# Row maxima of an attention as three bf16 parts: one bf16 product brings them over, sixteen subtract them

## The chip, the cores and the metric

The kernel runs on one core of one Trainium2 chip. The metric is the time of one execution on the device in microseconds, the median of several runs. The core's engines are TensorE (PE, and PEld for its weight loads), VectorE (DVE), ScalarE (ACT), GpSimd (POOL) and SyncE (SP, which issues most transfers).

## The reference

The inputs are 64 batches of 128 tokens with 128 features and, for each batch, a context of 120 rows. One layer is computed: cross attention with 16 heads of depth 8, then a feed-forward part with one shared expert and 8 routed ones, of which each token takes 2. The attention is what the change touches:

```python
q = _split_heads(query @ Wq + bq)
k = _split_heads(key @ Wk + bk)
v = _split_heads(value @ Wv + bv)
logits = jnp.einsum('bhqd,bhkd->bhqk', q, k) / jnp.sqrt(jnp.asarray(DEPTH, q.dtype))
attn = jax.nn.softmax(logits, axis=-1)
ctx = jnp.einsum('bhqk,bhkd->bhqd', attn, v)
...
x = x + _L0_xattn_ref(_layernorm(x, axis=-1), ctx_1024, ctx_1024, ...)
x = x + _L0_ffn_ref(_layernorm(x, axis=-1), ...)
```

The softmax needs, for each query and head, the largest logit subtracted before the exponential.

## The kernel before

The work has two stages. The first goes over 32 pairs of batches (`pairs_of`: two at either end written out, the others in a loop of two). The second goes over tiles of 256 routed tokens with their experts' weights, and the change does not touch it. Every engine runs its own program, written out by hand in order, and they meet in semaphores; an instruction waits in its place, and what stands behind it on its engine waits too.

In the body of pair n, TensorE does the attention of pair n from the transposed scores on, the attention of pair n + 1 up to its maxima, and the shared expert of pair n - 1. Below, b0 and b1 are the two batches of a pair.

The way of the maxima, for each batch:
- `scores_of` (PE): 16 products, four heads side by side in four groups of 32 rows, give the scores with the queries on the partitions.
- `maximum` (DVE, L648): two reductions give `row_max`, 128 queries by 16 heads.
- `max_split` (POOL, L370 and L372): each maximum is split into a high part (rounded to fp32r) and the rest. They are put into `spread`, which has 512 columns: for each of the four heads of a group a block of 128, and in it the high part at column 32 g and the rest at 32 g + 16.
- `max_transposed` (PE, L992): four f32 transposes bring `spread` into PSUM, so that the queries lie along the columns.
- `maxT_out` (ACT, L460): a copy of 128 x 512 to SBUF as fp32r.
- `scores_transposed` (PE): four f32 products of 512 columns (one a group, two passes each) compute the scores again, now with the keys on the partitions, and four fp32r products with `minus_ones`, 32 rows of -1 by 120 columns, take the maxima away by accumulation.
- `exps` (ACT, L467), then `pv` (PE).

The order around the change is set by the programs of the engines. On TensorE, in the body of a pair:

```python
gate_up(b4, 1 - p, 3)
max_transposed(after, 0)
down(b4, 2)
...
x2T(n)
...
down(b4, 5)
max_transposed(after, 1)
pe.wait_ge(s["hidden_done"], STEPS * b4 + 7)
router(n)
```

Here `gate_up` and `down` are products of the shared expert (`down` at L1077), `x2T` (L1038) transposes the second norm's output, `router` makes the router's logits. On GpSimd, in the body of a pair, in this order: `norm1(n + 2)` (L344, L346), `x_and_bias` (L359), `rows_out(n - 1)` (L394: four scatters of rows by indirect transfers, after `row_to` from VectorE), `max_split(n + 1, 0)`, `norm2(n)` (L350, L352), `max_split(n + 1, 1)`, `fill_rows(n)` (L381 to L386). VectorE applies `norm2` at L683 and multiplies the shared expert's hidden values at L758. `wait_apart` is a wait as an instruction of its own, with an empty one behind it; a plain `wait_ge` goes into the instruction that follows.

Of the kernel before, what the change touches and what calls it, by code (L numbers as in the profile page):

```python
# [4 lines left out]
F32R = mybir.dt.float32r  # L5
I32 = mybir.dt.int32
U32 = mybir.dt.uint32
BF16 = mybir.dt.bfloat16
ALU = mybir.AluOpType
ACT = mybir.ActivationFunctionType  # L10
AX = mybir.AxisListType

P = 128
BATCHES, KEYS, D = 64, 120, 128
PAIRS = BATCHES // 2
HEADS, DEPTH = 16, 8
GROUPS, IN_GROUP = 4, 4
SLOT = 32
HALF_SLOT = 16
LOW_AT = 16  # L20
BANK = 512
EXPERTS, TOP = 8, 2
# [22 lines left out]
LATER = TILES_B - EXPERTS  # L45
WARM_UP, WARM_BETWEEN = 12, 14
SHAPE_CONSTS = [P, IN_GROUP, P, EXPERTS, EXPERTS, LATER, 2]
SMALL_WEIGHTS = [D, D, D, D, EXPERTS, 1, 1, 1]


def build(nc, t):
# [3 lines left out]
    with ExitStack() as ctx:  # L55
        def sb(name, shape, dt=F32):
            return ctx.enter_context(nc.sbuf_tensor(name, shape, dt))
# [4 lines left out]
        def wait_apart(eng, semaphore, value):  # L62

            eng.wait_ge(semaphore, value)
            eng.nop(nofuse=True)

        def columns(packed, widths):

            ends = [sum(widths[:n + 1]) for n in range(len(widths))]
            return [packed[:, end - width:end] for end, width in zip(ends, widths)]  # L70
# [3 lines left out]

        shape_consts = sb("shape_consts", [P, sum(SHAPE_CONSTS)])
        ident, head_mask, before32, iota8, first_row, tile_nos, token_bits = columns(shape_consts, SHAPE_CONSTS)
        tile_no, token_of = tile_nos[0:1, :], token_bits.bitcast(I32)
# [4 lines left out]
        minus_half, table_cue = sb("minus_half", [P, 2]), sb("table_cue", [P, 1])  # L82
        minus_ones32, minus_ones = sb("minus_ones32", [P, KEYS]), sb("minus_ones", [P, KEYS], F32R)
        small_weights = sb("small_weights", [D, sum(SMALL_WEIGHTS)])
# [20 lines left out]
        q_masked = [sb(f"q_masked{n}", [D, 2, IN_GROUP, P]) for n in range(2)]  # L105
# [3 lines left out]
        row_max = [sb(f"row_max{b}", [P, HEADS]) for b in range(2)]  # L109
        spread = [sb(f"spread{b}", [P, IN_GROUP * (P + 1)]) for b in range(2)]  # L110
        maxT = [sb(f"maxT{b}", [P, IN_GROUP * P], F32R) for b in range(2)]
        probsT = [sb(f"probsT{b}", [KEYS, HEADS * P]) for b in range(2)]
# [52 lines left out]
        b_max = (ring[2], ring[0])  # L165
# [9 lines left out]
            "shape_loaded", "weights_loaded", "bo_loaded", "blanks_loaded", "shared_loaded", "awake_ready", "pool_consts", "dve_consts", "v_heads_ready", "zeroed",  # L175
            "minus_ones_set", "minus_ones_ready", "bo_done", "bo_ready", "shared_high_done", "shared_low_done",
            "x_loaded0", "x_loaded1", "ctx_loaded0", "ctx_loaded1",
            "stats1_done", "aggr1_done", "var1_done", "rstd1_done", "xn_done", "x_bo_done",
            "in_k_done", "xT_ready", "q_done", "v_done", "q_ready", "k_ready", "v_ready",
            "scores_done", "max_done", "max_high_done", "max_low_done", "maxT_done", "maxT_ready",  # L180
            "scoresT_done", "probsT_ready", "pv_done", "oT_ready", "heads_done", "inv_sum_done", "o_ready",
# [151 lines left out]
        def _(pool):  # L333
# [28 lines left out]
            def max_split(n, b, first=False):  # L362

                at = spread[b][:].rearrange("p (j c) -> p j c", c=P + 1)[:, :, 0:P].rearrange("p j (g r) -> p g j r", r=SLOT)
                high, low = at[:, :, :, 0], at[:, :, :, LOW_AT]
                maxima = row_max[b][:].rearrange("p (g j) -> p g j", j=IN_GROUP)
                if not first:
                    pool.wait_ge(s["maxT_done"], 2 * n - 1 + b)
                wait_apart(pool, s["max_done"], 4 * n + 2 * b + 2)
                pool.tensor_copy(high.bitcast(F32R), maxima).then_inc(s["max_high_done"], 1)  # L370
                pool.wait_ge(s["max_high_done"], 2 * n + b + 1)
                pool.tensor_tensor(low, maxima, high, ALU.subtract).then_inc(s["max_low_done"], 1)  # L372

# [69 lines left out]
        def _(act):  # L443
# [14 lines left out]
            def maxT_out(n, b):  # L458
                act.wait_ge(s["maxT_done"], 2 * n + b + 1)
                act.activation(maxT[b][:], b_max[b][:], ACT.Copy).then_inc(s["maxT_ready"], 1)  # L460

# [106 lines left out]
            act.activation(table_cue[:], minus_half[:, 0:1], ACT.Exp)  # L568
            act.wait_ge(s["minus_ones_set"], 1)
            act.activation(minus_ones[:], minus_ones32[:], ACT.Copy).then_inc(s["minus_ones_ready"], 1)  # L570
            xT_out(0)
# [48 lines left out]
        def _(dve):  # L620
# [15 lines left out]
            def q_out(n, p):  # L636

                dve.wait_ge(s["q_done"], n + 1)
                for b in range(2):
                    dve.scalar_tensor_tensor(  # L640
                        q_masked[p][:, b, :, :], b_q[:, b * P:(b + 1) * P].unsqueeze(1).broadcast_to([D, IN_GROUP, P]), bq,
                        head_mask.unsqueeze(2).broadcast_to([D, IN_GROUP, P]), ALU.add, ALU.mult).then_inc(s["q_ready"], 1)
# [198 lines left out]

            dve.memset(minus_ones32[:], -1.0).then_inc(s["minus_ones_set"], 1)

# [7 lines left out]
            dve.wait_ge(s["shape_loaded"], 16)  # L851
            q_out(0, 0)
            dve.tensor_copy(before[:], before32).then_inc(s["dve_consts"], 1)
            dve.tensor_copy(next_row[:], first_row).then_inc(s["dve_consts"], 1)
# [93 lines left out]
        def _(pe):  # L948
            def mm(o_, l_, r_, start=True, stop=True):
                return pe.matmul(o_, l_, r_, start=start, stop=stop)  # L950

            def group_rows(g):
                return slice(g * SLOT, (g + 1) * SLOT)
# [35 lines left out]
            def max_transposed(n, b):  # L989
                pe.wait_ge(s["max_low_done"], 2 * n + b + 1)  # L990
                for j in range(IN_GROUP):
                    last = pe.transpose(b_max[b][:, j * P:(j + 1) * P], spread[b][:, j * P:(j + 1) * P], ident)  # L992
                last.then_inc(s["maxT_done"], 1)

            def scores_transposed(n, p, b):

                pe.wait_ge(s["maxT_ready"], 2 * n + b + 1)
                for g in range(GROUPS):
                    mm(score_bank[g][0:KEYS, :], kT[p][group_rows(g), b * KEYS:(b + 1) * KEYS],
                       q_masked[p][group_rows(g), b, :, :].rearrange("e j q -> e (j q)"), stop=False)  # L1000
                for g in range(GROUPS):
                    last = mm(score_bank[g][0:KEYS, :], minus_ones[group_rows(g), :], maxT[b][group_rows(g), :], start=False)
                last.then_inc(s["scoresT_done"], 1)
# [174 lines left out]
            mm(b_wo[:, 0:D], bv_wide[:], wo).then_inc(s["bo_done"], 1)  # L1178
            pe.wait_ge(s["minus_ones_ready"], 1)
            pe.wait_ge(s["max_done"], 2)  # L1180
# [134 lines left out]
```

## Time and profile before

| | |
|---|---|
| median of 3 runs | 1371.2 us (1371.16 to 1373.46) |
| the profiled execution's own time | 1371.08 us |
| its span, first to last instruction | 1369.2 us |
| busy in the span: PE | 1342.3 us, 98% |
| PEld | 1229.7 us, 90% |
| DVE | 1013.9 us, 74% |
| ACT | 824.6 us, 60% |
| POOL | 495.1 us, 36% |
| mean granted TensorE clock | 0.991 of full |

The durations below are from the profiled execution. A timeline row has the start, how long the row's instructions lasted together, the engine, the line, the operation with the tiles it writes and reads, and the count; in brackets the engine's idle time before and what ended it. A product's row starts when it goes into the array; products follow each other faster than one lasts, so distances between starts tell what each costs.

### The profile page before, as it was taken

The page shows a single profiled execution, that of the slowest core. Times are in us where ns is not written, and L with a number is a line of the kernel's source. Part 1 is how long each engine was busy: PE and PEld are TensorE (multiplying, and loading weights), DVE is VectorE, ACT ScalarE, POOL GpSimd, SP SyncE. Part 2 cuts the span into 40 slices and gives each one's busy share as a digit, 9 for nine tenths or more (in the row PEclk, how much of TensorE's full clock was granted, in tenths as well). Part 3 has the DMA queues.
Part 4 walks back from the last instruction along what each step waited for, and adds up shares of the span by engine and source line. Part 5 has one row for each costly group of instructions (what it writes and reads, how often), then busy time and mean ns, then how long its engine had stood idle before and what let it go on. Part 6 is the DMA issues. An engine that isn't in the chain of part 4 may idle for free.

```text
span 1369.2 us, 41941 instructions
## 1 busy us (share of the span) xinstructions
PE 1342.3 (98%) x14212; PEld 1229.7 (90%) x14213; DVE 1013.9 (74%) x2919; ACT 824.6 (60%) x1795; POOL 495.1 (36%) x696
## 2 busy tenths in 40 slices
PE   7999999999999999999989999999999999999997
PEld 4788888888888888888789999999999999999997
DVE  5787787787877877877677777777777777777774
ACT  3657667566576675665745556555655565555553
POOL 2343443443434434434222333333333333333333
PEclk8899999999999999999999999999999999999999
DMA  5211011010110110100076766676667666767663
GB/s 169 52 36 32 25 38 30 27 36 25 34 32 25 38 29 28 36 25 27 20 146 183 201 184 196 189 201 184 197 190 201 182 199 190 201 180 200 189 201 54
DMA packets 93617, 151.75 MB, mean 111 GB/s; under 512 B 9616, under 2 KB 72848, under 8 KB 93584
## 3 DMA queue, kind: packets, MB, share of 16 engines
q1 hardware_dynamic: 69040, 133.48, 31.8%
q0 software_dynamic: 24544, 17.84, 7.7%
q8 instruction: 20, 0.33, 0.1%
q14 instruction: 13, 0.11, 0.0%
HBM read 126.07 MB, written 25.21 MB: 110 GB/s over the span
## 4 chain that ended last, share of the span: by engine, by line
PE 95%; ACT 1%; DVE 1%; issue 1%; POOL 1%; DMA 0%; POOLq 0%; DVEq 0%; ACTq 0%
PE scores L950 39%; PE b_y L1077 18%; PE ring L950 18%; PE ring L1077 9%; PE ring L1011 5%; PE ring L992 2%; PE ring L1210 1%; PE ring L1020 1%; PE ring L1026 1%; ACT probsT L467 1%; PE ring L1038 1%; PE ring L964 0%; PE ring L958 0%; POOL routed_rows L394 0%; PE b_y L950 0%
## 5 line engine op out<-in xcount | busy, mean ns | idle before, releaser
L431 POOL DMA_INDIRECT out_rows<-weighted,rows_in x142 | 220.6, 1554 | 438.7 <-DVE weighted L921 392.1
L950 PE MATMUL scores<-x_high,up_high 128*128 128x256 f32 (+1 forms) x1080 | 351.5, 326 | 1.5 <-DVE x_low L909 1.5
L594 ACT ACTIVATE silu<-scores 128x256 f32<-128x256 f32 x497 | 190.7, 384 | 218.6 <-PE scores L950 218.5
L758 DVE TENSOR_TENSOR hiddenT<-scores,silu 128x256 f32<-128x256 f32 x504 | 212.6, 422 | 133.4 <-ACT silu L594 128.9
L950 PE MATMUL scores<-x_low,up_high 128*128 128x256 f32 (+1 forms) x1080 | 303.5, 281 | 0.0
L950 PE MATMUL scores<-x_high,up_low 128*128 128x256 f32 (+1 forms) x1080 | 303.4, 281 | 0.0
L1077 PE MATMUL b_y<-down_tile,hiddenT 128*128 128x128 f32 x1904 | 293.2, 277 | 0.0
L1077 PEld LDWEIGHTS b_y<-down_tile,hiddenT 128*128 128x128 f32 x1904 | 251.4, 190 | 17.1 <-issue 17.0
L950 PEld LDWEIGHTS scores<-x_high,up_high 128*128 128x128 f32 (+1 forms) x1080 | 203.7, 189 | 1.7 <-issue 1.7
L950 PEld LDWEIGHTS scores<-x_low,up_high 128*128 128x128 f32 (+1 forms) x1080 | 204.0, 189 | 0.0
L950 PEld LDWEIGHTS scores<-x_high,up_low 128*128 128x128 f32 (+1 forms) x1080 | 201.7, 187 | 0.0
L394 POOL DMA_INDIRECT routed_rows<-rows,row_to x128 | 127.0, 992 | 194.8 <-DVE row_to L753 162.7
L777 DVE TENSOR_TENSOR up_low<-up_raw,up_high 128x476 fp32r<-128x476 f32 (+1 forms) x284 | 185.1, 652 | 13.6
L499 ACT ACTIVATE silu<-ring 128x256 f32<-128x256 f32 x217 | 83.2, 383 | 169.1 <-PE ring L950 169.1
L513 ACT ACTIVATE up_high<-up_raw 128x476 fp32r<-128x476 f32 (+1 forms) x284 | 168.2, 592 | 0.0
L648 DVE TENSOR_REDUCE row_max<-scores 128x8 f32<-128x960 f32 x128 | 147.1, 1150 | 11.8 <-PE scores L950 11.7
L950 PE MATMUL ring<-x_high,up_high 128*128 128x256 f32 (+1 forms) x465 | 150.5, 324 | 0.0
L1077 PE MATMUL ring<-down_tile,hiddenT 128*128 128x128 f32 x980 | 149.0, 274 | 0.0
L467 ACT ACTIVATE probsT<-scores 120x1024 f32<-120x1024 f32 x128 | 127.2, 1021 | 34.8 <-PE scores L950 34.0
L758 DVE TENSOR_TENSOR hiddenT<-ring,silu 128x256 f32<-128x256 f32 x217 | 91.9, 424 | 58.1 <-ACT silu L499 50.1
L950 PE MATMUL ring<-x_high,up_low 128*128 128x256 f32 (+1 forms) x465 | 130.8, 281 | 0.0
L1077 PEld LDWEIGHTS ring<-down_tile,hiddenT 128*128 128x128 f32 x980 | 130.7, 191 | 0.0
(151 smaller groups left out, 2272.3 us busy)
## 6 DMA issues: line engine op xcount, KB each, us to landing
up_raw<-in_up_all SPq DMA_DIRECT2D x72, 949.0 KB, 5.0
down_tile<-in_down_all SPq DMA_DIRECT2D x72, 512.0 KB, 7.4
rows_in<-routed_rows SPq DMA_DIRECT2D x71, 130.0 KB, 2.7
x_in<-in_x SPq DMA_DIRECT2D x32, 128.0 KB, 2.3
out_rows<-out_tile SPq DMA_DIRECT2D x32, 128.0 KB, 1.8
ctxT<-in_ctxT SPq DMA_DIRECT2D x32, 120.0 KB, 2.0
out_rows<-weighted,rows_in POOLq DMA_INDIRECT x142, 5.0
routed_rows<-blank_rows SPq DMA_DIRECT2D x8, 260.0 KB, 6.4
```

The source lines that it names most:

```text
L394: pool.indirect_dma_start(routed[:, :], bass.IndirectOffsetOnAxis(row_to[b][k][:, 0:1], 0), rows[:, b, k, :], None).then_inc(s["scattered" ...
L431: pool.indirect_dma_start(out[:, :], bass.IndirectOffsetOnAxis(rows_in[slot][:, h, AT_TOKEN:].bitcast(I32), 0), weighted[slot % 2][:, h, : ...
L467: act.activation(probsT[b][:, columns_], scores[0:KEYS, columns_], ACT.Exp, scale=DEPTH ** -0.5)\
L499: ins = act.activation(silu[step % 4][:], bank_[:, 0:WIDE], ACT.Silu)
L513: act.activation(up_high[n][:, pieces[piece]], up_raw[n][:, pieces[piece]], ACT.Copy).then_inc(s["high_ready"], 1)
L594: ins = act.activation(silu[step % 4][:], bank_[:, 0:WIDE], ACT.Silu)
L648: dve.tensor_reduce(row_max[b][:, half * 8:(half + 1) * 8].rearrange("p (g j) -> p g j", j=IN_GROUP), banks[:, :, 0:IN_GROUP * KEYS].rearr ...
L758: ins = dve.tensor_tensor(hiddenT[step % 4][:], bank_[:, WIDE:2 * WIDE], silu[step % 4][:], ALU.mult)
L777: dve.tensor_tensor(up_low[n][:, pieces[piece]], up_raw[n][:, pieces[piece]], up_high[n][:, pieces[piece]], ALU.subtract)\
L950: return pe.matmul(o_, l_, r_, start=start, stop=stop)
L1011: last = pe.matmul(b_pv[slot_ * SLOT:(slot_ + 1) * SLOT, (2 * b + half_) * P:(2 * b + half_ + 1) * P], v_heads[p][:, b, h // 2, second * H ...
L1077: last = pe.matmul(to[:, h * D:(h + 1) * D], hidden_[:, h * P:(h + 1) * P], down[:, step * D:(step + 1) * D], start=step == 0 and h == 0, ...
```

## The change

Each maximum is split into three bf16 parts: high, middle and low, at columns 0, 8 and 16 of the 32 that its group has in `spread`, which is now one block of 128 columns in bf16. `max_split` has four operations where it had two: cast, subtraction into `max_rest`, cast, subtraction. One bf16 product with a bf16 identity (`ident_bf`) brings all 16 heads' parts over. `maxT_out` copies 128 x 128 to bf16. In `scores_transposed` the four fp32r products become sixteen bf16 ones of 128 columns: `minus_pick` holds, for each of the four heads of a group, -1 at that head's three rows and 0 elsewhere, in 120 columns. `minus_ones` and the two operations that made it go; `ident_bf` and `minus_pick` are made by VectorE ahead of the loop, from four more columns of constants.

```diff
-LOW_AT = 16
+PARTS, PART_AT = 3, 8
...
-        minus_ones32, minus_ones = sb("minus_ones32", [P, KEYS]), sb("minus_ones", [P, KEYS], F32R)
+        ident_bf, minus_pick = sb("ident_bf", [P, P], BF16), sb("minus_pick", [P, IN_GROUP, KEYS], BF16)
...
-        spread = [sb(f"spread{b}", [P, IN_GROUP * (P + 1)]) for b in range(2)]
-        maxT = [sb(f"maxT{b}", [P, IN_GROUP * P], F32R) for b in range(2)]
+        spread = [sb(f"spread{b}", [P, GROUPS, SLOT], BF16) for b in range(2)]
+        max_rest = sb("max_rest", [P, GROUPS, IN_GROUP])
+        maxT = [sb(f"maxT{b}", [P, P], BF16) for b in range(2)]
...
             def max_split(n, b, first=False):
...
-                at = spread[b][:].rearrange("p (j c) -> p j c", c=P + 1)[:, :, 0:P].rearrange("p j (g r) -> p g j r", r=SLOT)
-                high, low = at[:, :, :, 0], at[:, :, :, LOW_AT]
+                high, middle, low = (spread[b][:, :, k * PART_AT:k * PART_AT + IN_GROUP] for k in range(PARTS))
                 maxima = row_max[b][:].rearrange("p (g j) -> p g j", j=IN_GROUP)
                 if not first:
                     pool.wait_ge(s["maxT_done"], 2 * n - 1 + b)
                 wait_apart(pool, s["max_done"], 4 * n + 2 * b + 2)
-                pool.tensor_copy(high.bitcast(F32R), maxima).then_inc(s["max_high_done"], 1)
+                pool.tensor_copy(high, maxima).then_inc(s["max_high_done"], 1)
                 pool.wait_ge(s["max_high_done"], 2 * n + b + 1)
-                pool.tensor_tensor(low, maxima, high, ALU.subtract).then_inc(s["max_low_done"], 1)
+                pool.tensor_tensor(max_rest[:], maxima, high, ALU.subtract).then_inc(s["max_rest_done"], 1)
+                wait_apart(pool, s["max_rest_done"], 2 * n + b + 1)
+                pool.tensor_copy(middle, max_rest[:]).then_inc(s["max_middle_done"], 1)
+                pool.wait_ge(s["max_middle_done"], 2 * n + b + 1)
+                pool.tensor_tensor(low, max_rest[:], middle, ALU.subtract).then_inc(s["max_low_done"], 1)
...
-                act.activation(maxT[b][:], b_max[b][:], ACT.Copy).then_inc(s["maxT_ready"], 1)
+                act.activation(maxT[b][:], b_max[b][:, 0:P], ACT.Copy).then_inc(s["maxT_ready"], 1)
...
+            dve.tensor_copy(ident_bf[:], ident).then_inc(s["pick_ready"], 1)
+            dve.tensor_scalar(minus_pick[:], max_mask.unsqueeze(2).broadcast_to([P, IN_GROUP, KEYS]), -1.0, None, ALU.mult)\
+               .then_inc(s["pick_ready"], 1)
...
             def max_transposed(n, b):
                 pe.wait_ge(s["max_low_done"], 2 * n + b + 1)
-                for j in range(IN_GROUP):
-                    last = pe.transpose(b_max[b][:, j * P:(j + 1) * P], spread[b][:, j * P:(j + 1) * P], ident)
-                last.then_inc(s["maxT_done"], 1)
+                mm(b_max[b][:, 0:P], spread[b][:].rearrange("q g r -> q (g r)"), ident_bf[:]).then_inc(s["maxT_done"], 1)
...
                 for g in range(GROUPS):
-                    mm(score_bank[g][0:KEYS, :], kT[p][group_rows(g), b * KEYS:(b + 1) * KEYS],
-                       q_masked[p][group_rows(g), b, :, :].rearrange("e j q -> e (j q)"), stop=False)
-                for g in range(GROUPS):
-                    last = mm(score_bank[g][0:KEYS, :], minus_ones[group_rows(g), :], maxT[b][group_rows(g), :], start=False)
+                    pe.matmul(score_bank[g][0:KEYS, :], kT[p][group_rows(g), b * KEYS:(b + 1) * KEYS],
+                              q_masked[p][group_rows(g), b, :, :].rearrange("e j q -> e (j q)"), start=True, stop=False, skip_group_check=True)
+                for j in range(IN_GROUP):
+                    for g in range(GROUPS):
+                        last = pe.matmul(score_bank[g][0:KEYS, j * P:(j + 1) * P], minus_pick[group_rows(g), j, :], maxT[b][group_rows(g), :],
+                                         start=False, stop=True, skip_group_check=True)
                 last.then_inc(s["scoresT_done"], 1)
...
+            (part[:, None] % PART_AT == np.arange(IN_GROUP)) & (part[:, None] % SLOT < PARTS * PART_AT),
```

No instruction changes its place against the others; some are replaced and some put in. The program of GpSimd in the body of a pair, from the scatters to the second split, before (`spread<-row_max` is the split, `var` and `rstd` the second norm; in brackets the semaphores waited for):

```order
L394 DMA routed_rows<-rows,row_to 69632x130 x3
L370 CAST spread<-row_max 128x4x4 [waits maxT_done,max_done]
L372 TENSOR_TENSOR spread<-row_max,spread 128x4x4 [waits max_high_done]
L350 TENSOR_SCALAR var<-mv 128x2 [waits aggr2_done]
L352 TENSOR_TENSOR rstd<-var,minus_half 128x2 [waits var2_done]
```

and with the change:

```order
L400 DMA routed_rows<-rows,row_to 69632x130 x3
L372 CAST spread<-row_max 128x4x4 [waits maxT_done,max_done]
L374 TENSOR_TENSOR max_rest<-row_max,spread 128x16 [waits max_high_done]
L376 CAST spread<-max_rest 128x4x4 [waits max_rest_done]
L378 TENSOR_TENSOR spread<-max_rest,spread 128x4x4 [waits max_middle_done]
L352 TENSOR_SCALAR var<-mv 128x2 [waits aggr2_done]
L354 TENSOR_TENSOR rstd<-var,minus_half 128x2 [waits var2_done]
```

Two operations more now stand between the scatters and the second norm, each waiting for the one ahead of it; TensorE's product waits for the last of the four.

## Rows read from the trace of the kernel before

**Rows 1.** The page: busy time of TensorE, and the chain that ended last by engine.

```profile
PE 1342.3 (98%) x14212; PEld 1229.7 (90%) x14213; DVE 1013.9 (74%) x2919; ACT 824.6 (60%) x1795; POOL 495.1 (36%) x696
...
PE 95%; ACT 1%; DVE 1%; issue 1%; POOL 1%; DMA 0%; POOLq 0%; DVEq 0%; ACTq 0%
```

**Rows 2.** Timeline of TensorE's products in one steady pair.

```profile
308.62 0.28 PE L950 MATMUL ring<-x_high,up_high 128*128 128x256 f32 x1
308.74 0.28 PE L950 MATMUL ring<-x_low,up_high 128*128 128x256 f32 x1
...
308.98 0.60 PE L992 MATMUL ring<-shape_consts,spread 128*128 128x128 f32 x4
309.42 0.61 PE L1077 MATMUL b_y<-down_tile,hiddenT 128*128 128x128 f32 x4
...
311.02 0.38 PE L1038 MATMUL ring<-shape_consts,xn 128*128 128x128 f32 x2
...
313.91 0.60 PE L992 MATMUL ring<-shape_consts,spread 128*128 128x128 f32 x4
314.35 0.51 PE L950 MATMUL ring<-small_weights,xnT 128*128 128x8 f32 x4
```

**Rows 3.** Timeline of TensorE's weight loads in the same pair.

```profile
300.19 0.14 PEld L950 LDWEIGHTS b_y<-picked,ones 128*128 128x128 bf16 x3
...
301.37 0.98 PEld L950 LDWEIGHTS scores<-kT,q_masked 32*128 32x128 f32 x32 [0.20 <-DVE q_masked L640]
...
308.88 0.46 PEld L992 LDWEIGHTS ring<-shape_consts,spread 128*128 128x128 f32 x4
...
314.24 0.53 PEld L950 LDWEIGHTS ring<-small_weights,xnT 128*128 128x128 f32 x4
```

**Rows 4.** Timeline of GpSimd in the same pair.

```profile
307.04 0.96 POOL L394 DMA_INDIRECT routed_rows<-rows,row_to  x1 [0.30 <-issue]
308.01 0.22 POOL L370 CAST spread<-row_max 128x16 fp32r<-128x16 f32 x1
308.31 0.23 POOL L372 TENSOR_TENSOR spread<-row_max,spread 128x16 f32<-128x16 f32 x1
...
308.87 0.72 POOL L352 TENSOR_TENSOR rstd<-var,minus_half 128x2 f32<-128x2 f32 x1
312.82 0.21 POOL L370 CAST spread<-row_max 128x16 fp32r<-128x16 f32 x1 [3.23 <-DVE row_max L648]
313.11 0.24 POOL L372 TENSOR_TENSOR spread<-row_max,spread 128x16 f32<-128x16 f32 x1
...
313.97 0.18 POOL L384 COPY token_i<-shape_consts 128x2 int32<-128x2 int32 x1
314.31 0.25 POOL L386 TENSOR_SCALAR shape_consts<-token_i 128x2 int32<-128x2 int32 x1 [0.16 <-POOL token_i L384]
```

**Rows 5.** Timeline of VectorE in the same pair.

```profile
309.94 0.60 DVE L683 TENSOR_SCALAR xn<-x,mv,rstd 128x128 f32<-128x128 f32 x2
...
313.73 0.43 DVE L758 TENSOR_TENSOR hiddenT<-ring,silu 128x256 f32<-128x256 f32 x1 [0.71 <-ACT silu L499]
```

**Rows 6.** Weight loads by tile: count: shortest/median/longest in ns, first and last start, form.

```profile
L1011 PEld LDWEIGHTS ring<-probsT,v_heads x2048: 106/110/110, 23.0 to 682.7; 120*32 120x32 f32 x187
...
L950 PEld LDWEIGHTS scores<-kT,q_masked x2048: 181/187/333, 8.9 to 668.6; 32*128 32x128 f32 x187
...
L950 PEld LDWEIGHTS b_y<-picked,ones x96: 95/95/96, 47.4 to 699.6; 128*128 128x128 bf16 x96
...
L992 PEld LDWEIGHTS ring<-shape_consts,spread x256: 137/141/231, 16.1 to 674.9; 128*128 128x128 f32 x128
```

**Rows 7.** Timeline at 648 us, GpSimd and weight loads: a split that TensorE waited for.

```profile
648.34 0.23 POOL L372 TENSOR_TENSOR spread<-row_max,spread 128x16 f32<-128x16 f32 x1
...
648.62 0.42 PEld L992 LDWEIGHTS ring<-shape_consts,spread 128*128 128x128 f32 x4 [2.54 <-POOL spread L372]
```

**Rows 8.** Timeline of ScalarE in the same pair: the copy of b1's maxima.

```profile
315.52 0.58 ACT L460 ACTIVATE maxT<-ring 128x512 fp32r<-128x512 f32 x1
```

More of the change, by code:

```diff
@@ L46 @@
 WARM_UP, WARM_BETWEEN = 12, 14
-SHAPE_CONSTS = [P, IN_GROUP, P, EXPERTS, EXPERTS, LATER, 2]
+SHAPE_CONSTS = [P, IN_GROUP, P, EXPERTS, EXPERTS, LATER, 2, IN_GROUP]
 SMALL_WEIGHTS = [D, D, D, D, EXPERTS, 1, 1, 1]
@@ L75, in build @@
         shape_consts = sb("shape_consts", [P, sum(SHAPE_CONSTS)])
-        ident, head_mask, before32, iota8, first_row, tile_nos, token_bits = columns(shape_consts, SHAPE_CONSTS)
+        ident, head_mask, before32, iota8, first_row, tile_nos, token_bits, max_mask = columns(shape_consts, SHAPE_CONSTS)
         tile_no, token_of = tile_nos[0:1, :], token_bits.bitcast(I32)
@@ L175, in build @@
             "shape_loaded", "weights_loaded", "bo_loaded", "blanks_loaded", "shared_loaded", "awake_ready", "pool_consts", "dve_consts", "v_heads_ready", "zeroed",
-            "minus_ones_set", "minus_ones_ready", "bo_done", "bo_ready", "shared_high_done", "shared_low_done",
+            "pick_ready", "bo_done", "bo_ready", "shared_high_done", "shared_low_done",
             "x_loaded0", "x_loaded1", "ctx_loaded0", "ctx_loaded1",
@@ L179, in build @@
             "in_k_done", "xT_ready", "q_done", "v_done", "q_ready", "k_ready", "v_ready",
-            "scores_done", "max_done", "max_high_done", "max_low_done", "maxT_done", "maxT_ready",
+            "scores_done", "max_done", "max_high_done", "max_rest_done", "max_middle_done", "max_low_done", "maxT_done", "maxT_ready",
             "scoresT_done", "probsT_ready", "pv_done", "oT_ready", "heads_done", "inv_sum_done", "o_ready",
@@ L568, in _ @@
             act.activation(table_cue[:], minus_half[:, 0:1], ACT.Exp)
-            act.wait_ge(s["minus_ones_set"], 1)
-            act.activation(minus_ones[:], minus_ones32[:], ACT.Copy).then_inc(s["minus_ones_ready"], 1)
             xT_out(0)
@@ L840, in slots_set @@
                 dve.memset(slots(p)[:, :, 0:3:2, DEPTH:DEPTH + 1], 1.0).then_inc(s["v_heads_ready"], 1)
-            dve.memset(minus_ones32[:], -1.0).then_inc(s["minus_ones_set"], 1)
             dve.memset(out_tile[0][:, 0, 0:1], 0.0).then_inc(s["out_stored"], 1)
@@ L1178, in _ @@
             mm(b_wo[:, 0:D], bv_wide[:], wo).then_inc(s["bo_done"], 1)
-            pe.wait_ge(s["minus_ones_ready"], 1)
+            pe.wait_ge(s["pick_ready"], 2)
             pe.wait_ge(s["max_done"], 2)
```

## The prediction, made before the changed kernel ran

> **What bounds the kernel now.** The page of the profile comes first: TensorE is busy 98% of the span and carries 95% of the chain that ended last [rows 1]. So only what changes TensorE's order of work counts, and an instruction taken from another engine counts only where TensorE waits for that engine. The second view is the timeline of one pair of batches in the steady part (299 to 320 us): TensorE goes from product to product with no idle time named [rows 2]. The third is the timeline of GpSimd for the same pair, which shows how late the maxima reach TensorE today [rows 4]. The changed work is done 32 times, once a pair, and only in the first 683 us [rows 6]; the routed experts behind it are untouched.
>
> I call the batches of a pair b0 and b1. In a pair TensorE brings b0's maxima over at 308.98 and b1's at 313.91; behind them stand the shared expert's product (309.42) and the router's (314.35) [rows 2]. Each bringing-over takes 0.44 us, twice a pair, 64 times in all: 28 us of TensorE.
>
> **What the change takes off TensorE.** Four f32 transposes become one bf16 product. Its stream of 128 columns is short: a single-pass product of 256 columns starts 0.12 us behind the one before it [rows 2], so 128 columns are 0.06 us. Behind it comes an f32 product, whose weights take 0.113 us (four loads of the router in 0.53 us, the last 0.19 long: 0.34 / 3) [rows 3]. So the step shrinks from 0.44 to about 0.11 us if nothing is waited for: 0.33 us a batch, **21 us in all**. That is the gross gain.
>
> **What the change adds on GpSimd.** Two operations become four, each waiting for the one before it. Today: a cast of 0.22 us at 308.01, 0.08 us of gap, a subtraction of 0.23 us from 308.31 to 308.54 [rows 4]. Added are a cast and a second subtraction. The second wait stands apart from its operation, so its gap is read from the one such pair in the trace: the copy ends at 313.97 + 0.18 = 314.15, what waits for it starts at 314.31, 0.16 us [rows 4]. Added: 0.16 + 0.22 + 0.08 + 0.23 = **0.69 us** a batch. Ends: 0.44 us if no gap counted, 0.85 us with 0.16 us at both gaps.
>
> **Where that lands, b0.** The cast starts the moment the fourth row scatter ends (307.04 + 0.96 = 308.00) [rows 4], so GpSimd and not VectorE sets its time. The last part would be ready at 308.54 + 0.69 = 309.23. Where TensorE did wait for this operation, its load came 0.05 us behind its end (648.34 + 0.23, then 648.62) [rows 7]. So the load moves from 308.88 [rows 3] to 309.28, a new wait of 0.40 us. The next product then starts some 0.02 + 0.11 us later, at 309.41, against 309.42 now. **At b0 the whole gain goes into the wait: 0.00 us.**
>
> **What is queued behind it.** Behind the b0 split GpSimd computes the second norm's root (308.87 to 309.59) [rows 4]; it ends 0.69 us later, at 310.28. VectorE applies it at 309.94 for 0.60 us [rows 5], so now from about 310.33 to 310.93. TensorE transposes the result at 311.02 [rows 2], its load 0.11 us earlier; the load would have to wait to 310.98, and a transposing load holds its product up by less than 0.06 us, so this product is 0.02 to 0.10 us late. Nothing hid this delay but 0.3 us of slack, and that is used up.
>
> **b1.** The cast starts behind VectorE's last maximum, at 312.82, and the subtraction ends at 313.34 [rows 4]; with 0.69 us it is 314.03, the load 314.08, and the router's product could follow at 314.21, which is 0.14 us earlier than 314.35. But the router also waits for the shared expert's seventh hidden value, which VectorE finishes at 313.73 + 0.43 = 314.16 [rows 5]. With 0.05 us and a load of 0.11 us that gives 314.32, plus the 0.02 to 0.10 us from the transposes. So b1 gives 0.00 to 0.07 us *back*, and not 0.33 us.
>
> Sum a pair: 0.00 to +0.07 us. Over 29 steady pairs 0 to +2 us. In the first two pairs and at 648.62 TensorE waits for the split already [rows 7], and the 0.69 us there costs about 0.3 us more than the product saves, three or four times, against about 0.3 us saved ahead of the loop: +0.7 us.
>
> **The transposed scores.** Four single-pass products of 512 columns, one per group of 32 rows and side by side, become sixteen of 128 columns in four rounds. Streamed, 512 columns are twice 0.12, 0.24 us; four rounds of 0.06 us are also 0.24 us. What can differ is the loading: now four loads of 120 columns pass under the long products of queries and keys, then each further round needs four new ones. That loads of four row groups run side by side and under a stream is in the trace: 32 loads of the f32 scores, eight rounds of four, take 0.98 us, the last 0.19 long: 0.79 / 7 = 0.113 us a round, the pace of one load, with four loads and four products issued in it [rows 3]. A bf16 load of 120 columns is not in the trace. Bounds: an f32 load lasts 110 ns for 32 columns and 187 for 128 [rows 6], 0.80 ns a column, so 120 such columns hold a round to 0.113 x 120 / 128 = 0.106 us; a bf16 load of 128 columns lasts 95 ns, and three of them in a row take 0.14 us, some 0.02 us apart [rows 3, 6]; the f32 loads of the transposes last 141 ns for 128 columns [rows 6], 57 above the 84 that the f32 line leaves at no columns, or 0.45 ns a column. I take the load of the same type, or at worst the rate of the transposes, 54 ns for 120 columns: both go under a round of 0.06 us. **Change: 0 us**; other end 3 x (0.106 - 0.06) = +0.14 us a batch.
>
> Here a rule of the Trainium skill speaks against the change. "TensorE: Matmul & The Clock Gate" says under "Weight-path perf modes" that the fast load is chosen only for 128 weights of a type other than FP32, and under "LDWEIGHTS" that a load takes its columns divided by 1.2 in ns: 100 ns at 120 columns. No row here shows a bf16 load narrower than 128; by that rule the sum would be +9 us, and it is the first rival.
>
> **What is free.** ScalarE copies 128 columns and not 512 (0.58 us today [rows 8]); TensorE does not wait for that copy in the steady pairs, so it is worth nothing. The added constants are built once ahead of the loop, under 0.5 us.
>
> Sum: 0 to +2 (pairs), +0.7, 0 (scores): about +1 us on the profiled execution's 1371.08 us, which is the runs' median, 1371.2 us: **1372 us**. A measurement of this kernel can tell about 0.2%, 2.7 us; so I forecast no change.
>
> **Rivals.**
> 1. *The loads bind* (ends slower). In the four rounds each load takes 0.106 us and hides the stream. Price: 0.14 x 64 = 9 us, **1381 us**. It decides once a 120-column load takes over 0.06 us. For it: every f32 load in the trace is that slow. Against: both bf16 loads and transposing loads are faster.
> 2. *The loads are not hidden at all*: 3 x 0.106 + 4 x 0.06 against 0.24 us, +0.32 x 64 = +20 us, **1392 us**. Against: the f32 scores hide theirs.
> 3. *GpSimd's four operations run closer*, and TensorE keeps some of the gain. The waits at b0, the transposes and the router all shift with the split, so each 0.1 us less is 0.1 us a pair, 3 us in all; at 0.44 us the gain is 0.25 x 30 = 7.5 us, **1364 us**. With no wait at all the 21 us would stand, 1350 us. For it: spans on GpSimd are rough. Against: its small operations here last 0.18 us or more, and dependent ones stand 0.08 us or more apart [rows 4]. A slower split, 0.85 us, costs 5 us, and stays in the forecast's spread.
>
> **How the numbers follow.** Forecast 0.62, own range 1368 to 1376 us; of this 0.42 within 0.2%, 0.07 faster and 0.13 slower, by the split's length. Rival 1: 0.25. Rival 2: 0.04. Rival 3: 0.09. Faster 0.07 + 0.09 = 0.16; same 0.42; slower 0.13 + 0.25 + 0.04 = 0.42. The range reaches to rivals 1 and 3 and leaves rival 2 and the far end of 3 out: 1366 to 1383 us.
>
> **What would show it.** Right: at b0 a wait of TensorE for GpSimd's last subtraction of some 0.4 us a pair, at b1 one of 0.2 to 0.3; the split 1.22 us long; the next products behind it at the old distance from the pair's start; the four rounds 0.06 us apart; the pair as long as before. Wrong: rounds 0.1 us or more apart, a pair shorter by over 0.1 us, or no named wait for GpSimd.

## The result and the profile after

The kernel with the change takes **1379.43 us** (median of 5 runs, 1378.79 to 1380.51). The kernel before took 1371.2 us beside it (5 runs, 1370.87 to 1373.46). The ratio is 1.0052, 95% interval 1.0041 to 1.0062: slower by more than a measurement can mistake for nothing, and inside the range that was given (1366 to 1383). The likeliest case, 1372 us and no change, did not come. The profiled execution took 1380.51 us, 9.4 us more than the one before, with a span of 1378.6 us and a mean granted clock of 0.986; it is the longest of the five, and the others have 0.988 and 0.989.

From the page of the changed kernel, busy time, then the chain that ended last, by engine and by line:

```profile
PE 1340.8 (97%) x14789; PEld 1225.2 (89%) x14789; DVE 1022.9 (74%) x2920; ACT 803.4 (58%) x1794; POOL 524.4 (38%) x824
...
PE 74%; POOL 10%; DVE 7%; issue 6%; ACT 2%; POOLq 1%; DMA 0%; DVEq 0%
PE scores L956 28%; PE b_y L1083 15%; PE ring L956 10%; PE ring L1083 9%; POOL routed_rows L400 8%; PE scores L1003 5%; DVE q_masked L644 3%; PE ring L1017 3%; PE ring L1216 1%; PE scores L1007 1%; DVE hiddenT L762 1%; ACT silu L505 1%; PE ring L1044 1%; DVE row_to L757 1%; PE ring L970 1%
```

TensorE is nearly as busy as before, but the chain has left it: 95% of it was TensorE's [rows 1], now 74%, and 8% are GpSimd's scatters, the work ahead of b0's split. The waits of the changed kernel name the places (total us, times, longest):

```profile
PEld ring L956 <- POOL spread L378: 16.5, 31, 3.1
DVE xn L687 <- POOL rstd L354: 16.5, 31, 3.2
PE ring L956 <- POOL spread L378: 10.7, 5, 2.9
...
PEld ring L956 <- DVE hiddenT L762: 9.1, 31, 0.3
```

All are named in the prediction: the load of b0's maxima waits for GpSimd's last subtraction, the second norm for the root queued behind the split, the router's load for the seventh hidden value. The five waits of a product for the split, 10.7 us together, lie at the two ends of the stage. One steady pair shows how the others follow; first GpSimd (start, us, engine, line, operation, tiles):

```profile
311.73 0.96 POOL L400 DMA_INDIRECT routed_rows<-rows,row_to  x1 [0.30 <-issue]
312.69 0.21 POOL L372 CAST spread<-row_max 128x16 bf16<-128x16 f32 x1
312.99 0.22 POOL L374 TENSOR_TENSOR max_rest<-row_max,spread 128x16 f32<-128x16 f32 x1
313.34 0.20 POOL L376 CAST spread<-max_rest 128x16 bf16<-128x16 f32 x1
313.62 0.22 POOL L378 TENSOR_TENSOR spread<-max_rest,spread 128x16 bf16<-128x16 f32 x1
313.81 0.22 POOL L352 TENSOR_SCALAR var<-mv 128x2 f32<-128x2 f32 x1
314.11 0.72 POOL L354 TENSOR_TENSOR rstd<-var,minus_half 128x2 f32<-128x2 f32 x1
```

The weight loads of the same pair:

```profile
313.89 0.10 PEld L956 LDWEIGHTS ring<-ident_bf,spread 128*128 128x128 bf16 x1 [0.27 <-POOL spread L378]
...
315.75 0.20 PEld L1044 LDWEIGHTS ring<-shape_consts,xn 128*128 128x128 f32 x2 [0.17 <-issue]
...
318.60 0.10 PEld L956 LDWEIGHTS ring<-ident_bf,spread 128*128 128x128 bf16 x1
319.00 0.52 PEld L956 LDWEIGHTS ring<-small_weights,xnT 128*128 128x128 f32 x4 [0.30 <-DVE hiddenT L762]
...
320.53 0.27 PEld L1007 LDWEIGHTS scores<-maxT,minus_pick 32*120 32x120 bf16 x12 [0.28 <-issue]
```

And the products:

```profile
313.31 0.28 PE L956 MATMUL ring<-x_high,up_high 128*128 128x256 f32 x1
...
313.96 0.66 PE L1083 MATMUL b_y<-down_tile,hiddenT 128*128 128x128 f32 x4
...
315.78 0.41 PE L1044 MATMUL ring<-shape_consts,xn 128*128 128x128 f32 x2
...
319.57 1.13 PE L1003 MATMUL scores<-q_masked,kT 32*120 32x512 f32 x8
320.53 0.41 PE L1007 MATMUL scores<-maxT,minus_pick 32*120 32x128 bf16 x16
320.86 0.71 PE L1083 MATMUL b_y<-down_tile,hiddenT 128*128 128x128 f32 x4
```

Take the shared expert's `x_high,up_high` product ahead of b0 as zero: 308.62 before, 313.31 now. The expert's next product came at 0.80 before [rows 2] and comes at 0.65 now, so of the 0.33 us saved, 0.15 was still there. At the transposes it is gone: 2.40 before [rows 2], 2.47 now. The trace names no releaser for their load's 0.17 us of idle time, but VectorE, which gives them their input, waited for the root behind the split:

```profile
315.03 0.60 DVE L687 TENSOR_SCALAR xn<-x,mv,rstd 128x128 f32<-128x128 f32 x2 [0.33 <-POOL rstd L354]
```

Before, it did not wait there [rows 5]. At the router's load it is 5.62 before [rows 3] and 5.69 now. The transposed scores cost what they did: from the first product of queries and keys to the next product behind the maxima's it is 320.86 - 319.57 = 1.29 us, and before

```profile
314.79 1.13 PE L950 MATMUL scores<-q_masked,kT 32*120 32x512 f32 x8
...
316.08 0.71 PE L1077 MATMUL b_y<-down_tile,hiddenT 128*128 128x128 f32 x4
```

316.08 - 314.79 = 1.29 us. Ten pairs later the transposes' load stands at 527.36 us, a distance of (527.36 - 315.75) / 10 = 21.16 us a pair; before it was (521.65 - 310.91) / 10 = 21.07:

```profile
310.91 0.25 PEld L1038 LDWEIGHTS ring<-shape_consts,xn 128*128 128x128 f32 x2
...
521.65 0.25 PEld L1038 LDWEIGHTS ring<-shape_consts,xn 128*128 128x128 f32 x2
```

The steady pair is 0.09 us longer.

Between the first four pairs and the last two that gives 27 x 0.09 = 2.4 us. Where the rest of the 9.4 us in the two profiled executions lies is read from the loads of the queries, 64 of them, two a pair (first and last start). The first of them to the 64th: 7.3 to 660.0 us before, 7.0 to 667.9 now, 8.2 us more. The first four pairs' loads alone, in the changed kernel:

```profile
L956 PEld LDWEIGHTS ring<-xT,small_weights x8: 186/188/189, 7.0 to 71.2; 128*128 128x128 f32 x8
```

and in the kernel before:

```profile
L950 PEld LDWEIGHTS ring<-xT,small_weights x8: 186/188/189, 7.3 to 67.5; 128*128 128x128 f32 x8
```

The first three pairs take 64.2 us instead of 60.2, **+4.0 us**. The last distance between two pairs is 25.36 us instead of 23.63, +1.7. Behind the last pair 1.5 us more go by, in the second stage, which the change does not touch: there the granted clock is 0.53 from 721 to 724 us and 0.90 from 724 to 727, 3.4 us at 1.2 GHz that the kernel before does not have at that place. The first pair begins 0.3 us earlier. So the steady pairs are nearly as forecast, and the two ends, for which +0.7 us had been put down, cost about 6 us.

At the end of the loop the mechanism is that of [rows 7]. Before, the load waited 2.54 us for the split; now:

```profile
655.35 0.10 PEld L956 LDWEIGHTS ring<-ident_bf,spread 128*128 128x128 bf16 x1 [3.15 <-POOL spread L378]
```

and behind that wait the clock falls, which it does not do behind the wait of the kernel before. The stretches below (from:to, length, busy time of each engine, then the granted clock, DMA share, GB/s) are those of the changed kernel:

```profile
10.00:26.00 16.00, 9.96 (x120) 6.07 (x118) 10.57 (x23) 5.55 (x11) 4.91 (x14) 0.57 0.37 147
31.00:46.00 15.00, 10.60 (x94) 7.08 (x98) 7.87 (x28) 5.67 (x13) 5.44 (x17) 0.54 0.57 128
655.00:662.00 7.00, 6.57 (x43) 6.35 (x43) 3.17 (x7) 2.76 (x8) 3.50 (x12) 0.76 0.00 0
```

and of the kernel before:

```profile
10.00:26.00 16.00, 11.12 (x107) 6.68 (x104) 10.55 (x23) 6.51 (x11) 4.09 (x10) 0.68 0.37 147
31.00:46.00 15.00, 12.26 (x104) 7.80 (x108) 9.23 (x36) 6.60 (x14) 4.66 (x13) 0.66 0.50 112
648.00:655.00 7.00, 6.38 (x55) 6.14 (x59) 3.61 (x8) 4.01 (x8) 3.60 (x12) 1.00 0.03 10
```

A stretch has the lower level, 1.2 GHz, for a share s of it, and the mean is then 1 - s/2. In the first two stretches that is 16 x 0.64 + 15 x 0.68 = 20.4 us before, and 16 x 0.86 + 15 x 0.92 = 27.6 us now; in the third, 7 x 0.48 = 3.4 us now and none before. TensorE's waits for the split in the first two are longer: its load for b1 of the second pair waited 1.36 us before, at 38.15, and 2.14 now, at 40.09.

### The profile page after: what moved, and what is told of

It reads as the page before. It is cut to its first block, busy times and chain, and to the rows that moved or that the text cites. A ratio compares the mean times of both kernels' runs of the same rounds, so it can differ in the third digit from the quotient of the medians.

```text
span 1378.6 us, 43286 instructions
## 1 busy us (share of the span) xinstructions
PE 1340.8 (97%) x14789; PEld 1225.2 (89%) x14789; DVE 1022.9 (74%) x2920; ACT 803.4 (58%) x1794; POOL 524.4 (38%) x824
## 4 chain that ended last, share of the span: by engine, by line
PE 74%; POOL 10%; DVE 7%; issue 6%; ACT 2%; POOLq 1%; DMA 0%; DVEq 0%
PE scores L956 28%; PE b_y L1083 15%; PE ring L956 10%; PE ring L1083 9%; POOL routed_rows L400 8%; PE scores L1003 5%; DVE q_masked L644 3%; PE ring L1017 3%; PE ring L1216 1%; PE scores L1007 1%; DVE hiddenT L762 1%; ACT silu L505 1%; PE ring L1044 1%; DVE row_to L757 1%; PE ring L970 1%
## 5 line engine op out<-in xcount | busy, mean ns | idle before, releaser
L956 PE MATMUL ring<-x_low,up_high 128*128 128x256 f32 (+1 forms) x465 | 130.6, 281 | 0.0
```

## The experiments

All compute the reference's function but one, whose expectation names the part left out. Each was timed in 5 rounds; "before" is the kernel before on the same chip. Pair lengths are those of the steady pairs. The kernel before took 1371.2 us beside the changed kernel and 1372.9 to 1373.2 beside the experiments, so times are compared across these to within some 2 us.

**The split made longer, TensorE's work left as it was.** GpSimd gets two more dependent operations that nobody needs; the f32 transposes and products stay.

```diff
                 pool.wait_ge(s["max_high_done"], 2 * n + b + 1)
+                pool.tensor_tensor(max_rest[0][:], maxima, high, ALU.subtract).then_inc(s["max_rest_done"], 1)
+                wait_apart(pool, s["max_rest_done"], 2 * n + b + 1)
+                pool.tensor_copy(max_rest[1][:], max_rest[0][:]).then_inc(s["max_middle_done"], 1)
+                pool.wait_ge(s["max_middle_done"], 2 * n + b + 1)
                 pool.tensor_tensor(low, maxima, high, ALU.subtract).then_inc(s["max_low_done"], 1)
```

> The kernel before, with GpSimd's split made as long as the changed one (a subtraction into a spare tile and a copy of it stand between its cast and its subtraction; their results are not used). Everything else is the kernel before: f32 transposes, four fp32r products. Theory 'the wait': TensorE, which had 0.3 to 0.4 us to spare at each bringing-over, waits 0.4 us at b0 and 0.2 to 0.3 us at b1, so a steady pair grows from 21.07 to 21.65 to 21.75 us; with 28 steady pairs +16 to +19 us, and with the first and last pairs 1388 to 1396 us. Rival 'the loads bind' (the sixteen bf16 products cost the time, the split is hidden): the products are not in this kernel, so 1371 to 1373 us.

Measured: 1394.11 us against 1373.17, ratio 1.0149 (1.0134 to 1.0164); the pair 21.59 us, +0.52, a little under the forecast. The wait shows at b0, with 0.28 us where 0.4 was expected:

```profile
320.36 0.42 PEld L997 LDWEIGHTS ring<-shape_consts,spread 128*128 128x128 f32 x4 [0.28 <-POOL spread L377]
```

The longer split alone costs about 21 us. Between this kernel and the changed one, with four operations in either split, lies what TensorE saves: 21.59 - 21.16 = 0.43 us a pair. So the change is the sum of two large parts of opposite sign, +0.52 and -0.43 when taken in this order.

**The split kept short, TensorE's work as changed.** The middle cast and the second subtraction go, so the third part of the maxima is missing.

```diff
-                pool.tensor_tensor(max_rest[:], maxima, high, ALU.subtract).then_inc(s["max_rest_done"], 1)
...
-                pool.tensor_tensor(low, max_rest[:], middle, ALU.subtract).then_inc(s["max_low_done"], 1)
+                pool.tensor_tensor(middle, maxima, high, ALU.subtract).then_inc(s["max_low_done"], 1)
```

> The changed kernel without the middle cast and the second subtraction: the split has two operations again and the maxima two bf16 parts, so what is left out is the third part of each maximum. Theory 'the wait': with the split at its old length TensorE keeps 0.33 us at b0; at b1 the router's product is still held by the seventh hidden value, so a steady pair is 21.07 - 0.36 = 20.7 us, and the time 1358 to 1364 us. If the hidden value does not hold it, 20.4 us and 1350 to 1355 us. Rival 'the loads bind': the four rounds cost 0.14 us a batch more, so a pair of 21.0 us and 1368 to 1372 us.

Measured: 1361.43 us, ratio 0.9918 (0.9905 to 0.9930); the pair 20.73 us, -0.34. The whole gain of b0 comes through and none of b1's, because the router's load still waits for the seventh hidden value:

```profile
329.12 0.52 PEld L952 LDWEIGHTS ring<-small_weights,xnT 128*128 128x128 f32 x4 [0.31 <-DVE hiddenT L758]
```

Taken in this order the two parts are -0.34 for TensorE's work and then 21.16 - 20.73 = +0.43 for the longer split. They meet at the same waits, so the size of each depends on which is there first.

**The width of the new loads.** `minus_pick` gets 128 columns a head instead of 120 (VectorE clears the unused columns of the scores once).

```diff
-        ident_bf, minus_pick = sb("ident_bf", [P, P], BF16), sb("minus_pick", [P, IN_GROUP, KEYS], BF16)
+        ident_bf, minus_pick = sb("ident_bf", [P, P], BF16), sb("minus_pick", [P, IN_GROUP, P], BF16)
...
-                        last = pe.matmul(score_bank[g][0:KEYS, j * P:(j + 1) * P], minus_pick[group_rows(g), j, :], maxT[b][group_rows(g), :],
+                        last = pe.matmul(score_bank[g][:, j * P:(j + 1) * P], minus_pick[group_rows(g), j, :], maxT[b][group_rows(g), :],
```

> The changed kernel with minus_pick 128 columns wide, not 120, so that each of the sixteen bf16 products writes 128 rows of PSUM, of which 8 are not read; ahead of the loop VectorE also clears the columns of those banks that the first scores leave unwritten. Theory 'the stream binds': the rounds stay 0.056 us apart and the time within 1 us of 1379 us, though the loads get shorter. Rival 'the loads bind': a round falls from 0.1 us, the pair by 0.2 to 0.3 us, the time to 1371 to 1374 us.

Measured: 1379.61 us, ratio 1.0045 (1.0033 to 1.0057), against 1379.43 of the change. By tile (count, shortest/median/longest ns, first and last start), with 120 columns:

```profile
L1007 PEld LDWEIGHTS scores<-maxT,minus_pick x1024: 128/128/219, 19.8 to 688.0; 32*120 32x120 bf16 x171
L1007 PE MATMUL scores<-maxT,minus_pick x1024: 214/214/309, 20.6 to 688.1; 32*120 32x128 bf16 x171
```

and with 128:

```profile
L1008 PEld LDWEIGHTS scores<-maxT,minus_pick x1024: 92/93/147, 19.0 to 687.9; 32*128 32x128 bf16 x171
```

The narrower load does last longer, 128 ns against 93, and it makes no difference to the time. Sixteen products last 0.41 us in the timeline above, the last of them 0.21, so the rounds are (0.41 - 0.21) / 3 = 0.07 us apart or less. If each round had to wait for a load of its own, they would be at least 0.128 apart; the loads overlap instead, twelve of them (three rounds) in 0.27 us.

**GpSimd's program shifted.** Forty empty instructions ahead of GpSimd's first norm, before the loop.

```diff
+            for _ in range(40):
+                pool.nop(nofuse=True)
             norm1(0)
```

> The changed kernel with 40 empty instructions ahead of GpSimd's first norm, nothing else. In the changed kernel GpSimd's first scatter in the loop starts 3.1 us after its last wait ended (0.9 us in the kernel before), and an 8 KB packet of the instruction queue lands in between. Theory 'refill': the added operations moved the place where GpSimd's program is refilled into that gap; moved on by 40 instructions, the first scatter follows its wait by about 0.9 us again and the time falls by 2 to 3 us, to 1376 to 1378 us. Rival 'entry of the loop': the delay belongs to the jump into the loop; it stays at 3.1 us, and the time at 1379 us.

Measured: 1376.59 us, ratio 1.0025 (1.0016 to 1.0034), 2.8 us under the change; the pair stays at 21.14. The first scatter inside the loop, in the changed kernel, waits for nothing that the trace shows:

```profile
53.87 1.23 POOL L400 DMA_INDIRECT routed_rows<-rows,row_to  x1 [9.41 <-issue]
```

The DMA view of 50.8 to 53.8 us holds one packet of an instruction queue:

```profile
q14 instruction: 1, 0.01, 0.8%
```

and with the forty instructions the scatter follows its data again, as it did before:

```profile
50.41 1.23 POOL L400 DMA_INDIRECT routed_rows<-rows,row_to  x1 [7.21 <-DVE row_to L759]
```

In the changed kernel the maxima's load behind that scatter waited 2.77 us, at 60.12; here 0.55, at 56.65. The first three pairs take 59.9 us. Not all of this is the shift. The third pair, in which that scatter lies, is 2.2 us shorter; the first two, which end before it, are 2.0 us shorter and begin 0.8 us later. In their time the mean clock is 0.68 against 0.57 (10 to 26 us) and 0.77 against 0.54 (31 to 46 us), so 17 us at 1.2 GHz and not 27.6, though the split has the same four operations.

**The early waits filled.** The change with products of zeros, which nobody reads, in TensorE's waits ahead of the loop (22) and in the first pair (19).

```diff
+            def keep_awake(times, to=None):
...
             pe.wait_ge(s["v_ready"], 1)
+            keep_awake(6, b_y)
             max_transposed(0, 0)
+            keep_awake(5, b_y)
```

> The changed kernel with the same products of zeros in TensorE's early waits and nothing else. Theory 'clock': about 3 of the 8 us that the change costs are the longer stretches at 1.2 GHz in the first 45 us (27 us of them, 20 in the kernel before): without them 1373 to 1377 us. If the early loss is the waits themselves, and the clock only shows them, 1378 to 1381 us.

Measured: 1376.09 us, ratio 1.0027 (1.0017 to 1.0036), 3.3 us under the change; the pair stays at 21.15. The clock of the first stretch is now full, of the second nearly:

```profile
10.00:26.00 16.00, 13.99 (x204) 8.14 (x200) 12.57 (x32) 7.34 (x13) 4.88 (x14) 1.00 0.41 160
31.00:46.00 15.00, 12.95 (x175) 8.07 (x178) 8.82 (x36) 7.98 (x16) 5.49 (x17) 0.89 0.46 91
```

**GpSimd's order.** The change, with the last of the four scatters moved behind b0's split and the second norm.

```diff
-                    rows_out(n - 1)
+                    rows_out(n - 1, range(3))
                 if has_next:
                     max_split(n + 1, 0)
                 norm2(n)
+                if number != 0:
+                    rows_out(n - 1, range(3, 4))
```

> The changed kernel with GpSimd's program in another order: three of the four scatters, the split of b0, the second norm, the fourth scatter. The three parts and the sixteen products stay. b0's maxima are there 0.2 us before the third scatter ends, so the split runs 1.3 us earlier than in the changed kernel and ends before TensorE comes to it; the second norm gets its input only at the old time, so it is no later than in the kernel before. Theory 'the wait': TensorE keeps 0.33 us at b0 and the transposes are not late; b1 is still held by the seventh hidden value: a pair of 20.7 us, 28 times 0.43 us less than 21.16, and 1365 to 1369 us. If the scatters set the pace in another way (the fourth one, 1.3 us later, holding the next pair's rows), no gain: 1378 to 1380 us.

Measured: 1362.84 us against 1372.86, ratio 0.9940 (0.9926 to 0.9953); the pair 20.74 us, the same as with the short split. With four operations in the split and no wait at b0, b0's gain is back. The time is 2 us under the forecast, which did not count the ends. The last distance between pairs is 22.71 us instead of 25.36: TensorE's wait for the split there is 1.9 us, not 3.15, and the clock stays at full behind it. With the short split that distance was 24.47, with a wait of 2.5 us and 3.4 us at 1.2 GHz behind it, so the loss at the loop's end is in part the clock.

**The order alone.** The same move in the kernel before, without the change.

> The kernel before with GpSimd's program in the new order alone (three scatters, split of b0, second norm, fourth scatter): no bf16 parts. Theory 'the wait': in the kernel before TensorE does not wait for the split in the steady pairs, so the order is worth nothing there, a pair stays at 21.07 us; only near the end of the stage, where TensorE waited 2.5 us for a late split, about 1.2 us are won: 1369 to 1372 us. If the order by itself were what made the later versions fast, 1362 to 1366 us.

Measured: 1371.14 us against 1373.12, ratio 0.9985 (0.9976 to 0.9994); the pair 21.07 us. The move is worth 2.0 us without the change, and 16.6 us with it (1379.43 to 1362.84): it pays because the split has become long. (The second figure is between runs beside which the kernel before took 1371.2 and 1372.86 us.)

**The router's wait too.** On top of the order, the router's product goes into a bank that does not need the seventh hidden value to be done, and ahead of b1's bringing-over. For the new bank TensorE's wait for the copied logits, `raw_logits_out`, moves ahead of the next pair's inputs.

```diff
-            b_x2, b_router = ring[2], ring[1]
+            b_x2, b_router = ring[2], ring[0][:, BANK // 2:]
...
+                router(n)
                 if not last:
                     max_transposed(after, 1)
-                if not first:
-                    pe.wait_ge(s["hidden_done"], STEPS * b4 + 7)
-                router(n)
```

> The kernel of the run before with the router's product in another PSUM bank (columns 256 to 271 of the one that takes b1's maxima, which the change left free), so that it no longer waits for the seventh hidden value, and ahead of b1's bringing-over. Theory: b1's bringing-over now comes 0.44 us later than the split needs, no wait is left at either batch, and both batches give their 0.33 us: a pair of 20.35 to 20.45 us, 1356 to 1360 us. If something else held b1 (ScalarE's table load and copies before the next exponentials), the pair stays at 20.7 us and the time at 1365 to 1369 us.

Measured: 1354.23 us, ratio 0.9865 (0.9850 to 0.9881), 2 us under the forecast as in the run that it builds on; the pair 20.46 us. That is 0.61 us under the kernel before, of 0.66 forecast as the gross gain. No named wait is left at either batch:

```profile
327.07 0.53 PEld L958 LDWEIGHTS ring<-small_weights,xnT 128*128 128x128 f32 x4
327.44 0.18 PEld L958 LDWEIGHTS ring<-ident_bf,spread 128*128 128x128 bf16 x1
```

**With the early waits filled**, as above:

> The kernel of the run before with products of zeros (128 x 512, bf16, into a bank that is not in use) put into TensorE's waits ahead of the loop and in the first pair: 22 ahead of the loop, 19 in the first pair. Theory 'clock': in the changed kernel TensorE's granted clock stands at 1.2 GHz for 27 us of the first 45 us; with the waits filled it stays at 2.4 GHz, the first two pairs get 2 to 5 us shorter, 1352 to 1357 us. If the products only stand in the way, 1358 to 1362 us.

Measured: 1350.78 us, ratio 0.9843 (0.9830 to 0.9857), 3.4 us gained and 1.2 under the forecast.

**And GpSimd's program shifted** by the forty instructions:

> The fastest version so far (scatters around the split, router's product moved ahead, early waits filled) with the 40 empty instructions of the refill run ahead of GpSimd's first norm. Its third pair still lasts 22.9 us against 20.4 to 20.5 in the steady part, and a refill of GpSimd's program lands at 46.7 us ahead of the first scatter at 48.9. Theory 'refill': the third pair falls to about 21 us and the time by 1 to 2 us, 1348.5 to 1350 us. If the delay is the loop's entry, no change: 1350 to 1352 us.

Measured: 1349.51 us against 1373.12, ratio 0.9825 (0.9810 to 0.9839), the fastest here. The intervals of the last two overlap. The first scatter in the loop stands at 46.19 us instead of 48.86 and the third pair is 1.6 us shorter, but the last distance between pairs is 1.4 us longer, 23.79 against 22.41. TensorE's wait for the split there is 1.9 us in both; the clock behind it is not the same. With the shift and without it:

```profile
624.00:630.00 6.00, 4.29 (x25) 4.09 (x26) 3.19 (x7) 1.18 (x4) 3.88 (x9) 0.76 0.10 33
```
```profile
626.00:632.00 6.00, 4.31 (x34) 3.95 (x35) 3.73 (x7) 1.79 (x6) 3.93 (x9) 1.00 0.10 33
```

So the same wait went with a fall of the clock in one execution and with none in the other; what decides between them is not shown.

## Why the prediction was right or wrong

- **Gross gain of TensorE, 0.33 us a batch: right.** With both waits removed 0.61 of 0.66 us a pair came through.
- **GpSimd, +0.69 us: nearly right.** The split lasts 1.15 us (312.69 to 313.84), not 1.22, so 0.62 were added. The cast at 313.34 stands 0.13 us behind the operation ahead of it, where 0.16 had been read from another pair.
- **b0, nothing kept: a little off.** The load stands 0.58 us behind the product taken as zero (313.89), where it stood 0.26 behind it [rows 2, 3]: 0.32 us late, not 0.40, and 0.15 us were kept.
- **The second norm behind the split, 0.02 to 0.10 us late: right**, 0.07. What b0 had kept was lost here.
- **b1 held by the seventh hidden value: right.** The router's load stands 0.07 us later than before, and names that wait; the short split shows it from the other side, where b1 gave nothing either. The wait of 0.2 to 0.3 us for GpSimd that was expected at b1 did not come: the split ended 5.24 us behind the product taken as zero (318.55), where 314.03 - 308.62 = 5.41 had been reckoned, and the load stands at 5.29, against 5.18 before.
- **The pair, 0.00 to +0.07: measured +0.09.**
- **"In the first two pairs and at 648.62 ... +0.7 us": the step that failed.** The places were right and the price was not: the two ends cost 4.0 + 1.7 us in the profiled executions. The term counted how much later the split ends, and took TensorE's speed and GpSimd's start as given. Two things came on top. TensorE ran some 7 us longer at 1.2 GHz in the first 46 us, and 3.4 us at the loop's end; filling the early waits gives 3.3 us back. That the longer waits brought the clock down is not shown: with the shifted program the split is as long and the time at 1.2 GHz less than in the kernel before, 17 us against 20. And the first scatter in the loop began 3.4 us later, 1.2 of them because VectorE had its data later (50.70 us against 49.48) and 2.2 with a packet of an instruction queue in its idle time; shifting the program gives 2.8 us back, in part by the clock. The two gains need not add up.
- **Transposed scores, 0 us: right**, 1.29 us before and after, though the load lasts 128 ns where 95 or less had been taken. Rival 1 forecast 1381 us, close to what was measured, and its mechanism is not there: rounds are 0.07 us apart or less, and 128 columns change nothing.
- **The range: held by luck.** The forecast's own range, 1368 to 1376 us, does not hold 1379.43. The wider one does because it was drawn out to rival 1, whose mechanism is absent. What put the time there is the loss at the two ends, which no rival named, and 0.52% is more than the 0.2% up to which no change had been forecast.

The rule weighed in the prediction, in the Trainium skill's "TensorE: Matmul & The Clock Gate", is half borne out. "Weight-path perf modes" has the fast load for 128 weights only, and the rows agree: 93 ns at 128 columns, 128 at 120. The length under "LDWEIGHTS" would be 100 ns at 120 columns; the measurement, 128 ns, decides. The 9 us set against the forecast do not follow, as the loads overlap. (They are rival 1's, at 0.106 us a load; 100 ns a load would make it 3 x 0.04 x 64 = 7.7 us, an estimate.)

## What to carry to other kernels

Where an engine is 98% busy, an instruction saved on it is worth only as much as the next thing that it waits for is early: follow each saved stretch to the next product that has a semaphore, and price what stands behind the lengthened work in its queue. Here the change was worth -0.43 us a pair on TensorE and +0.52 on GpSimd, or -0.34 and +0.43 in the other order, and one scatter moved behind the split and one product moved to another bank turned +8 us into -19. Steady-state arithmetic does not price the ends of a loop, where waits are long already: there the waits can also go with a lower clock, which differs between executions with the same wait, and forty empty instructions moved a stall of GpSimd.

## What the runs showed of the hardware

- **A stall of GpSimd at the loop's entry, perhaps a refill of its program.** In the changed kernel GpSimd's first scatter in the loop was held from 50.7 us, when VectorE had its data ready, to 53.87 (1.0 us before: 49.48 to 50.45), with one packet of instruction queue 14 at 51.87. Before, such a packet came at 61 us, where no other engine waited for GpSimd. That the packet holds GpSimd's instructions is inferred: with forty empty instructions ahead of the loop none lies between 48 and 60 us, and the stall went. In the version with everything the same forty took the scatter from 48.86 us to 46.19. The Trainium skill's "Runtime: NRT & Kernel Launch", under "Instruction fetch mechanics", says that an engine fetches its program in blocks of 16 KiB and that a taken branch to a block it does not hold must wait for the fetch; the packets of queue 14 are of about 8 KB here (0.11 MB in 13), where the measurement decides, and the stall is 3.2 us.
- **TensorE's clock can fall behind long waits, and filling them pays.** Products of zeros in the early waits, 41 in all, brought 3.3 us in the changed kernel (1379.43 to 1376.09, the kernel before beside them at 1371.2 and 1372.86) and 3.4 us in the version with both waits removed (1354.23 to 1350.78), with the clock at 0.89 or more in the stretches where it had been at 0.68 or less. It does not fall behind every such wait: near the loop's end, behind waits of 1.9 us with and without the forty instructions, it stood at 1.2 GHz for 3.4 us in one and nowhere in the other; behind 2.5 us it fell with the short split and not in the kernel before.
- A stall of 3.2 us between the first and second scatter near the loop's end (646 to 651 us) is in the kernel before as well, at 641 to 645. No packet of an instruction queue lies in 640 to 654.5 us of either, so no refill is seen there, and a packet is not the only thing that goes with a stall of this length. Its cause was not tried.
